# First mixture routed batch by batch, two attention steps' stacks put together on TensorE

## The diff under test

Routing of the first mixture: batch 0 is turned, scored and ranked inside step 11, batch 1 and the feed-forward of batch 2 in the last loop turn, and batches 2 and 3 after it. The feed-forward's norms use fused operations (`scale_shift`), the biases are added by GpSimd ahead of use, the length of a token comes from the variance that the norm has already, and the gain of steps 10 and 11 is applied on VectorE. The centroids are prepared some steps earlier. The shared expert's up products are spread through the chain, and the first group's tokens are taken before the second group's slot rows are made.

Stacks of steps 0 and 12: no store and no load. TensorE multiplies the parts by slices of shifted identities, so that each dimension of each part lands in its row, in three blocks of 32 rows; ScalarE copies each bank of two heads from PSUM into the stack. Their mask row is row 96 in place of row 72; rows 64 and up of the buffer are filled with ones again before it is used for steps 3 and 15. Parts of the diff:

```diff
+BLOCK = 32
+BUILT_ROWS = NPART * BLOCK
+STACK_ROWS = BUILT_ROWS + 1 + NPART
...
+        shifts = sb("shifts", [P, (2 * NPART - 1) * P], BF16)
+        ident_b = shifts[:, (NPART - 1) * P:NPART * P]
...
-        FF_TURN, FF_UP, FF_DOWN, FF_INNER, FF_OUTER, FF_END = 2, (3, 5), 7, 8, 4, 13
+        FF_TURN, FF_UP, FF_DOWN, FF_INNER, FF_OUTER, FF_END = 2, (3, 5), 7, 8, 12, 15
+        CENTROIDS, CENTROIDS_TURNED = 15, 2
+        TURN_FIRST, SCORE_FIRST, ROUTE_FIRST = 4, 6, (8, 9, 10)
+        FF_TURN_LATE, FF_UP_LATE, SCORE_LATE, SHARED_LATE = 1, (3, 12), 13, 14
...
+        BANKS_BUILT = [(0, 0), (0, 1), (1, 0), (1, 1)] + [(c, p) for p in range(2, 8) for c in range(2)]
+        BUILT_FIRST = {SEGMENTS[0][0]: 4, SEGMENTS[1][0]: 10}
+        BUILD_AFTER = {SEGMENTS[0][0]: (1, 3, 5, 7, 9, 11), SEGMENTS[1][0]: (1, 3, 5)}
...
+                if built(n):
+                    return
+                rows = NPART * DH
...
                     if i + 2 < hi:
-                        store_parts(i + 2)
-                        if i + 1 == SEGMENTS[1][0]:
+                        if not built(i + 2):
+                            store_parts(i + 2)
+                        if built(i + 1):
                             send_max(i + 1, 0)
                         load_parts(i + 2)
-                    if lo <= i + 1 < hi and i + 1 != SEGMENTS[1][0]:
+                    if lo <= i + 1 < hi and not built(i + 1):
...
+                if not built(n):
+                    pe.wait_ge(q_resid, n + 1)
+                pe.matmul(psK if built(n) else psA, Wk[:, n // B, :], source(n), start=True, stop=True).then_inc(k_done, 1)
...
+            def build_stacks(n, banks):
+
+                for k in banks:
+                    c, pair = BANKS_BUILT[k]
+                    if c == 0 and k < 2:
+                        pe.wait_ge(q_split, n + 1)
+                    if c == 1 and pair == 0:
+                        pe.wait_ge(k_split, n + 1)
+                    if k >= 4:
+                        pe.wait_ge(stack_put, banks_of(n) + k - 3)
+                    parts = (q_parts, k_parts)[c][:, n % 2, :, :]
+                    for j in range(2):
+                        for part in reversed(range(NPART)):
+                            rows = NPART * DH if part == 0 else BLOCK
+                            at = (NPART - 1 - part) * P + 2 * pair + j
+                            for block in range(NPART):
+                                mm = pe.matmul(psS[BLOCK * block:BLOCK * block + rows, k % 4, j * S:(j + 1) * S],
+                                               shifts[:, at:at + NH * (rows - 1) + 1:NH],
+                                               parts[:, part if c == 0 else block, :], start=part == NPART - 1, stop=part == 0,
+                                               skip_group_check=True)
+                    mm.then_inc(put_together, 1)
...
+                ff_turn(3)
+                ff_up(3, 0)
+                ff_up(3, 1)
+                ff_down(3)
+                shared_up(0)
+                turn_for_router(2)
+                router_logits(2)
+                shared_up(1)
+                turn_for_router(3)
+                router_logits(3)
+                shared_up(2)
+                shared_up(3)
...
+                            if built(i + 2):
+                                build_stacks(i + 2, range(BUILT_FIRST[i + 2]))
+                        if i == FF_LAST - 1 and lo == 0:
+                            if j == CENTROIDS_TURNED:
+                                turn_centroids()
+                            if j == TURN_FIRST:
+                                turn_for_router(0)
+                            if j == SCORE_FIRST:
+                                router_logits(0)
+                        if i == FF_LAST and lo == 0:
+                            if j == FF_TURN_LATE:
+                                ff_turn(FF_INSIDE)
+                            if j in FF_UP_LATE:
+                                ff_up(FF_INSIDE, FF_UP_LATE.index(j))
+                            if j == SCORE_LATE:
+                                turn_for_router(1)
+                                ff_down(FF_INSIDE)
+                                router_logits(1)
...
+                            if built(i + 1) and chunk in BUILD_AFTER[i + 1]:
+                                build_stacks(i + 1, next_banks(i + 1, chunk))
...
+            def put_stacks(n, banks):
+
+                for k in banks:
+                    c, pair = BANKS_BUILT[k]
+                    if c == 0:
+                        act.wait_ge(q_rows_ready, 1 if n < B else 5)
+                    elif n < B:
+                        act.wait_ge(k_rows_ready, 1)
+                    act.wait_ge(put_together, banks_of(n) + k + 1)
+                    act.activation((stackQ, stackK)[c][0:BUILT_ROWS, n % 3, 2 * pair:2 * pair + 2, :],
+                                   psS[:, k % 4, :].rearrange("p (h t) -> p h t", h=2), ACT.Copy).then_inc(stack_put, 1)
...
+            def scale_shift(dst, src, par, gain, shift):
+
+                for t in range(QB):
+                    mm = dve.scalar_tensor_tensor(dst[:, t, :], src[:, t, :], mv[:, par, t, 0:1], gain(t),
+                                                  ALU.subtract, ALU.mult)
+                link(mm)
+                for t in range(QB):
+                    mm = dve.scalar_tensor_tensor(dst[:, t, :], dst[:, t, :], rstd[:, par, t:t + 1], shift(t),
+                                                  ALU.mult, ALU.add)
+                return mm
...
+            def rank_groups(b0, b1, last):
+
+                n, nt, ts = G0 + E0, QB * (b1 - b0), slice(QB * b0, QB * b1)
+                dve.wait_ge(pow_out, 1 + b1)
+                dve.wait_ge(rscore_done, b1)
+                scores = ps[:, m_at["o", FF_LAST - 1, 1 if b0 == 0 else 0] % 3, S:S + nt * n].rearrange("p (t e) -> p t e", t=nt)
+                dve.tensor_tensor(scs[:, ts, :], scores, norm_x[:, 1, ts].rearrange("p (t o) -> p t o", o=1)
+                                  .broadcast_to([P, nt, n]), ALU.mult).then_inc(logits_read, 1)
+                dve.wait_ge(logits_read, masks_made + last)
+                gs, gt, eq = scs[:, ts, 0:G0], g_gt[:, ts, :, :], g_eq[:, ts, :, :]
+                gj = gs.rearrange("p t (o j) -> p t o j", o=1).broadcast_to([P, nt, G0, G0])
+                gi = gs.rearrange("p t (i o) -> p t i o", o=1).broadcast_to([P, nt, G0, G0])
+                dve.tensor_tensor(gt, gj, gi, ALU.is_gt)
+                link(dve.tensor_tensor(eq, gj, gi, ALU.is_equal))
+                low = lower[:, :, :].rearrange("p (o i) j -> p o i j", o=1).broadcast_to([P, nt, G0, G0])
+                link(dve.tensor_tensor(eq, eq, low, ALU.mult))
+                link(dve.tensor_tensor(gt, gt, eq, ALU.add))
+                link(dve.tensor_reduce(g_rank[:, ts, :], gt, AX, ALU.add))
+
+            def rank_experts(b0, b1):
+
+                n, nt, tiles = G0 + E0, QB * (b1 - b0), range(QB * b0, QB * b1)
+                ts = slice(tiles.start, tiles.stop)
+                link(dve.tensor_scalar(g_in[:, ts, :], g_rank[:, ts, :], float(max(1, G0 // 2)), None, ALU.is_lt))
+                dve.tensor_scalar(g_pen[:, ts, :], g_in[:, ts, :], 1e9, -1e9, ALU.mult, ALU.add)
+                es = scs[:, ts, G0:n]
+                link(dve.tensor_tensor(es, es, bias0[:, :].rearrange("p (o e) -> p o e", o=1)
+                                       .broadcast_to([P, nt, E0]), ALU.add))
+                es4 = es.rearrange("p t (g c) -> p t g c", g=G0)
+                sp4 = [nt, G0, E0 // G0]
+                link(dve.tensor_tensor(es4, es4, g_in[:, ts, :].rearrange("p t (g o) -> p t g o", o=1)
+                                       .broadcast_to([P] + sp4), ALU.mult))
+                link(dve.tensor_tensor(es4, es4, g_pen[:, ts, :].rearrange("p t (g o) -> p t g o", o=1)
+                                       .broadcast_to([P] + sp4), ALU.add))
+                for t in tiles:
+                    mm = dve.max(top_v[:, t, :], scs[:, t, G0:n])
+                link(mm)
+                for t in tiles:
+                    mm = dve.max_index(top_i[:, t, :], top_v[:, t, :], scs[:, t, G0:n])
+                link(mm)
+
+            def choose_experts(b0, b1):
+
+                nt, ts = QB * (b1 - b0), slice(QB * b0, QB * b1)
+                nk, ks = nt * K0, slice(QB * b0 * K0, QB * b1 * K0)
+                link(dve.tensor_copy(top_f[:, ts, :], top_i[:, ts, 0:K0]))
+                tf = top_f[:, ts, :].rearrange("p t k -> p (t k)")
+                link(dve.tensor_tensor(hot[:, ks, :], iota_e[:, :].rearrange("p (o e) -> p o e", o=1)
+                                       .broadcast_to([P, nk, E0]),
+                                       tf.rearrange("p (k o) -> p k o", o=1).broadcast_to([P, nk, E0]), ALU.is_equal))
+                hv = hot[:, ks, :].rearrange("p (t k) e -> p t k e", k=K0)
+                ch = w_rows[:, ts, 0:2 * E0].rearrange("p t (c e) -> p c t e", c=2)
```

(116 more changed lines are left out.)

316 lines of the change are left out of this document (151 added, 165 removed).

## The program it belongs to

```python
def mha(q, k, v):                       # 20 times (5 layers x 4 batches)
    scores = einsum('bhqd,bhkd->bhqk', q, k) / sqrt(8)      # masked
    return einsum('bhqk,bhkd->bhqd', softmax(scores), v)

# decoder block ends: x = ln(x + relu(x @ ff_w1 + ff_b1) @ ff_w2 + ff_b2), then x = layernorm(x + block)

def first_mixture(x):                   # 1024 tokens, 32 experts in 8 groups, top 4, capacity 160
    shared = silu(x @ sg) * (x @ su) @ sd
    xn = l2norm(x)
    group_scores  = xn @ l2norm(group_centroids).T
    expert_scores = xn @ l2norm(expert_centroids).T + bias
    # best 4 groups, then best 4 experts within them; gates = softmax(top_scores)
    pos = cumsum(onehot) - 1; keep = pos < capacity
    h = silu(buf @ wg) * (buf @ wu); out_e = h @ wd          # buf: tokens by expert and slot
    return shared + sum(gate * out_e[expert, pos])
```

## Baseline

| what | value |
|---|---|
| time, median of 3 (range) | 734.99 us (733.58 to 739.36) |
| the profiled execution, its span | 738.91 us, 737.2 us |
| PE busy | 596.3 us (81%) |
| DVE busy | 497.0 us (67%) |
| ACT busy | 328.5 us (45%) |
| POOL busy | 197.5 us (27%) |
| mean granted TensorE clock | 0.892 |
| window 270 to 280 us: PE busy, clock | 7.99 us, 0.53 |
| window 300 to 310 us: PE busy, clock | 6.88 us, 0.67 |
| window 410 to 440 us: PE busy, clock | 4.32 us, 0.50 |

### Profiler output for the unedited kernel

The page is one execution under the profiler, slowest core; times in us unless marked ns, Lnnn a source line. Parts: engine busy times, 40 slices in busy tenths (PEclk is TensorE's granted clock), DMA queues, the critical chain, the costliest instruction groups (busy, mean ns, idle before and its releaser), DMA issues.

```text
span 737.2 us, 15137 instructions
## 1 busy us (share of the span) xinstructions
PE 596.3 (81%) x5394; PEld 416.4 (56%) x5394; DVE 497.0 (67%) x1751; ACT 328.5 (45%) x698; POOL 197.5 (27%) x249
## 2 busy tenths in 40 slices
PE   4789999999999876849999035899999986438994
PEld 1556655555555545639999013466655543237993
DVE  3767899998888757773435238777989962674434
ACT  2156656666766642303444013466657664003440
POOL 6111111122221234047650674301111000015402
PEclk9999999999999987678999557899999998556998
DMA  4454554323323270016872144433422221002310
GB/s 108 125 119 126 135 130 102 100 63 75 95 74 77 65 236 3 29 24 150 246 205 47 46 121 110 103 70 84 102 60 73 55 67 36 15 5 60 110 31 28
DMA packets 67020, 64.68 MB, mean 88 GB/s; under 512 B 8105, under 2 KB 61026, under 8 KB 64354
## 3 DMA queue, kind: packets, MB, share of 16 engines
q1 hardware_dynamic: 64018, 57.68, 29.9%
q0 software_dynamic: 2928, 6.04, 3.9%
HBM read 51.14 MB, written 12.06 MB: 86 GB/s over the span
## 4 chain that ended last, share of the span: by engine, by line
PE 47%; DVE 22%; issue 11%; DMA 9%; POOL 5%; ACT 3%; SPq 2%; POOLq 0%; DVEq 0%; ACTq 0%
PE ps L759 5%; DMA stackK<-k_parts_dram 5%; PE ps L780 5%; PE ps L1003 5%; PE ps L737 4%; DVE ps L1468 4%; PE ps L766 3%; PE ps L1017 3%; PE ps L1111 2%; PE ps L1074 2%; POOL arena L2165 2%; PE ps L1085 2%; PE ps L794 2%; DVE mx L1472 2%; DMA stackQ<-mT 2%
## 5 line engine op out<-in xcount | busy, mean ns | idle before, releaser
L1233 ACT ACTIVATE arena<-ps 128x512 f32<-128x512 f32 (+1 forms) x320 | 173.4, 553 | 81.5 <-PE ps L766 69.9
L1472 DVE TENSOR_REDUCE mx<-ps 128x2 f32<-128x256 f32 (+1 forms) x192 | 109.8, 596 | 31.9 <-PE ps L743 25.7
L737 PE MATMUL ps<-stackK,stackQ 73*128 73x256 bf16 (+1 forms) x640 | 119.6, 273 | 13.6 <-DMA stackK<-k_parts_dram 9.8
L759 PE MATMUL ps<-stackQ,stackK 76*128 76x256 bf16 (+1 forms) x640 | 118.9, 268 | 6.1 <-DMA stackQ<-mT 5.9
L1468 DVE CUSTOM_DVE_ANT_0 ps<-ps,given 128x256 f32<-128x256 f32 x256 | 101.0, 451 | 4.6 <-PE ps L737 4.0
L780 PE MATMUL ps<-arena,v_aug 128*32 128x256 f32 (+1 forms) x1280 | 95.5, 372 | 1.9 <-ACT arena L1233 1.1
L737 PEld LDWEIGHTS ps<-stackK,stackQ 73*128 73x128 bf16 x640 | 63.6, 102 | 42.9 <-DMA stackK<-k_parts_dram 11.5
L759 PEld LDWEIGHTS ps<-stackQ,stackK 76*128 76x128 bf16 x640 | 51.2, 100 | 61.0 <-issue 25.7
L2139 POOL TENSOR_TENSOR rstd<-var_eps,neg_half 128x2 f32<-128x2 f32 x36 | 25.3, 703 | 200.7 <-DVE var_eps L1529 200.7
L2150 POOL DMA_INDIRECT slot_rows<-x_dram,tok x40 | 44.1, 1103 | 45.0 <-DVE tok L1740 34.9
L2101 POOL TENSOR_TENSOR q_parts<-q_rest,q_parts 128x256 bf16<-128x256 f32 x20 | 13.4, 669 | 135.7 <-ACT q_parts L1225 135.7
(11 more groups left out here) (301 smaller groups left out, 1105.7 us busy)
## 6 DMA issues: line engine op xcount, KB each, us to landing
stackQ<-q_parts_dram SPq DMA_DIRECT2D x54, 192.0 KB
stackK<-k_parts_dram SPq DMA_DIRECT2D x18, 576.0 KB
q_parts_dram<-q_parts SPq DMA_DIRECT2D x60, 64.0 KB
k_parts_dram<-k_parts SPq DMA_DIRECT2D x20, 192.0 KB, 2.1
slot_y_dram<-y_rows SPq DMA_DIRECT2D x32, 80.0 KB
wg_b<-in_L_ffn_wg SPq DMA_DIRECT2D x8, 256.0 KB, 3.9
wu_b<-in_L_ffn_wu SPq DMA_DIRECT2D x8, 256.0 KB, 4.4
wd_b<-in_L_ffn_wd SPq DMA_DIRECT2D x8, 256.0 KB, 5.3
```

Of the source, the lines that this page charges most:

```text
L737: mm = pe.matmul(psM[:, at % 3, j * S:j * S + kw], stackQ[0:KEY_ROWS, buf, h, qb * P:(qb + 1) * P], stackK[0:KEY_ROWS, buf, h, 0:kw], star ...
L759: mm = pe.matmul(psE[:, at % 3, i * S + q0:(i + 1) * S], stackK[:, buf, h, kb * P:(kb + 1) * P], stackQ[0:ALL_ROWS, buf, h, q0:S], start=n ...
L1233: act.activation(probsT[:, unit % 3, i:i + 2, q0:S], psE[:, at % 3, :].rearrange("p (h q) -> p h q", h=2)[:, :, q0:S], ACT.Exp, scale=SCAL ...
L1472: mm = dve.tensor_reduce(mx[:, qb, h:h + 2], psM[:, at % 3, :].rearrange("p (h k) -> p h k", h=2)[:, :, 0:kw], AX, ALU.max, negate=True)
```

## Forecast, written ahead of the run

Around the first mixture it took a serial chain of short VectorE, TensorE, ScalarE and GpSimd steps as the bound, TensorE mostly at 1.2 GHz. 735 - 14.5 - 1 + 1.5 + 3, rounded to 724 us, range 713 to 736.

## On the chip

Slower: a run takes 2.8% more time than it did.

The changed kernel takes 756.43 us (median of 5 runs, 752.44 to 764.82) where the kernel before takes 734.1 us in the same comparison: a ratio of 1.028, 95% interval 1.0238 to 1.0322. It is slower by 22 us by the medians and by 20.6 us by the ratio, which leaves out one slow execution, the one of 764.82 us. The forecast was 724 us.

The account below looks back on a forecast made before the run.

Parts of the forecast that it names:

- the first mixture's chain would shorten by 14 to 15 us: Routing before the experts: only batch 3's feed-forward and routing of batches 2 and 3 trail attention; positions at 299, from 313.72.
- 1.5 us of extra work in the last steps: Last attention steps: routing products and ranks moved into them would cost back perhaps 1.5 us.
- The ranking of half the rows: First mixture's routing, after batch 3's scores at 291: ranking put at 6.5 us, with positions at 299.
- Both terms around it: Around the ranking: batch 3's scores reached at 291, and 1.5 us lost to work moved into the last attention steps.
- the first token list, taken a group earlier: After the positions, on the path to the experts: taking the list one group earlier gives 1 us more.
- a bank (18 products) costs 0.65 to 0.9 us: Stacks on TensorE: estimated from eight value products in 0.57; 12 of 16 banks between step 0's scores, 8 to 11 us.
- the forecast's bad case: Built steps 0 and 12: a bank costs 1.3 us, by issue rather than columns, losing 7 us more in each.
- step 0's stacks would lose 3 us at the start: Step 0: bank products on TensorE, a shorter maximum's transfer, step 1's loads behind it; 3 us counted lost.
- step 12's stacks would gain nothing: Step 12: the 5.80 load goes, ten banks at a low clock replace it, and GpSimd's gathers hold the chain.
- the root that the forecast named: Step 12: the root at 458.44 in the kernel before, up to which the chain would hang on GpSimd's gathers.
- The way to 744 us: Slower side: 1.3 us a bank and 6 us of routing gain eaten by full steps; slower by over 1%: chance 0.07.

## Review

### Why the prediction was wrong

**The cause.** The change made the kernel 22 us slower (734.1 to 756.4) through the way in which the stacks of steps 0 and 12 are put together. With the old stacks and the new routing the kernel took 732.3 us. The larger part is what the new stacks did to one transfer queue: loading step 1 before sending step 0's maximum, and refilling the rows of ones early, brought 756.4 down to 739.4. So 17 us are the order and the timing of transfers (13 by the ratios to the kernel before). The rest is TensorE's products: with two thirds of the stack products left out as well it took 730.3, another 9 us (11.5 by the ratios). Which part is the larger is not clear of the noise by the times alone; the traces speak for the transfers, as the two orders gave back 21.4 of the 26.1 us lost from step 0 to step 3 and from step 12 to step 15. The routing wins 2 to 3.5 us where 14 were forecast. Together that is -2 + 17 + 9 = 24 for a measured 22, or by the ratios -3.5 + 13.3 + 11.5 = 21.3 for 20.6.

Point by point:

- *That the first mixture's chain would shorten by 14 to 15 us net of nothing but 1.5 us of extra work in the last steps.* The ranking of half the rows was sized rightly: 8.2 us from the last scores to the positions, for 8 forecast. Both terms around it were mis-sized. From the last exponential of step 11 to the positions, 10.3 us went in the changed kernel (9.4 with the new routing and the old stacks), where 14.5 were forecast: the last scores came 29.8 us after that exponential (30.7 with the old stacks), and the forecast put them at 291, 25.6 after its end in the kernel before (265.4). And step 11's own exponentials took 5.0 us longer (4.5 with the old stacks), three times the 1.5 forecast. With the old stacks the trace shows a norm of the feed-forward ahead of the row maxima on VectorE. TensorE then idled 2.7 us where it had idled 1.4, its granted clock from 250 to 260 us was 0.66 where it had been 1.00, and four up products took 2.07 us, the pace of the lower level (1.2 GHz), in place of 1.13. That this order is the reason was not tried. At the end, in the changed kernel, batch 3's down products were done at 309.4 us and its norm began at 312.17, behind batch 1's ranks and batch 2's second norm: another 2.8 us. That was not tried either.
- *That the first token list, taken a group earlier, would give 1 us.* The last operation of the list began 5.3 us after the positions in place of 6.6, but the first expert product came 17.4 us after them in place of 17.6: 0.2 us.
- *That a bank (18 products) costs 0.65 to 0.9 us.* Right for most banks, and by luck: the range was drawn from eight value products in 0.57 us, 71 ns each, which would make 1.28 us for 18. Between step 0's scores 36 products, two banks, took 1.47 us. The first two banks of each built step took 2.57 us, 1.29 a bank, the price of the forecast's bad case; at step 12 the granted clock was 0.50 there.
- *That step 0's stacks would lose 3 us at the start.* This is the step that failed most, by its cost and by the wait it left out: 18.4 us went between the first exponentials of step 0 and step 3. I had seen that step 1's loads would go behind the maximum, and counted only step 0's lateness; I did not follow them to the scores of step 1, which waited 7.2 us. And the refill of the rows of ones had no term at all: it is 1.8 us of VectorE in slot 8 of step 1's turn, but the queue waited for it with step 3's loads, and step 2's maximum then took 7.02 us behind them.
- *That step 12's stacks would gain nothing, because the chain then hangs on GpSimd's gathers.* The number was right up to step 12's own exponentials, which stayed 140 us behind the positions (139.4 and 140.1). The reason was not: with two thirds of the products left out, the root that the forecast named came 138.9 us after the positions in place of 144.1 (140.7 in place of 143.5 with both orders put back). So the products of the ten banks (8.59 us in all) held the chain by 3 to 5 us, and it was luck that this came out near what the load of 5.80 us had cost. Then the same refill, in step 13, had its part in the 7.7 us lost between steps 12 and 15, and refilling early gave 5.9 of them back. The forecast had looked at the built step and not at the step that inherits its buffer.
- *The way to 744 us.* It named the products as the danger, at 1.3 us a bank, and 6 us of the routing gain. Both were real: two thirds of the products took 9 to 11.5 us, and the routing gave some 11 us less than forecast. What it lacked is the queue, and the time ended 12 us above it.

### What to carry to other kernels

When a transfer is taken off a queue, the waits that stay in that queue's program decide what comes out: go through the issuing engine's list entry by entry, with the time at which each wait is met, before counting a gain. A small transfer that the next product needs (here 12 KB) must not stand behind a megabyte, nor a megabyte behind a wait for something small.

A step that leaves a buffer in another state than the others do puts its price on the step that uses the buffer next. Look three steps on, in the stage where the buffer comes round.

Work moved into a full pipeline is not free because its engine has idle shares: look at which operation it stands ahead of. Here 4.5 of 9.4 us were given back in the step that took the work in; that the order did it is read from the trace and not tried.

### What the runs showed of the hardware

Products with 32 or 24 output rows in three different column blocks do run side by side, for the queries with the same part streaming in each block and for the keys with a different one in each: 36 of 256 columns took 1.47 us, 41 ns each, where a pair of score products of 256 columns took 0.22, 110 ns each (27.06 in the chain). That is 2.7 times the rate. The Trainium skill, page "TensorE: Matmul & The Clock Gate", section "Why this matters for your kernels", gives 2.38 for three such tiles of 512 columns; this trace, with 256 columns, is somewhat better than that.

```profile
27.06 0.22 PE ps L806 x2
```

The price of such a bank depends on the clock. At step 12 the first 36 products took 2.57 us at a granted clock of 0.50 (1.2 GHz), 71 ns each, and a bank at 1.00 (2.4 GHz) took 0.66 us, 37 ns each. Timeline of TensorE:

```profile
444.46 2.78 PE L783 MATMUL ps<-q_parts,shifts 128*32 128x256 bf16 x36 [1.01 <-POOL q_parts L2315]
447.03 2.09 PE L783 MATMUL ps<-k_parts,shifts 128*32 128x256 bf16 x36
...
448.95 0.82 PE L783 MATMUL ps<-q_parts,shifts 128*32 128x256 bf16 x18
```

The first 36 products of step 0 took the same 2.57 us (11.27 to 13.84), though the profile's windows show a granted clock of 1.00 there. The case leaves that open.

A transfer of 12 KB issued right behind 1.2 MB of loads took 7.02 us in one place and 6.33 in another.

The granted clock in step 0 differed between kernels whose TensorE does the same there. Between 20 and 30 us it was 1.00 in the changed kernel and 0.71 in the two kernels with early refills and all products. From 10 to 15 us, before it fell, TensorE was busy for 3.87, 3.84 and 3.91 us in the three, and step 0's exponentials began at 35.4 and 38.4 us. Windows of that stretch, the changed kernel and then the kernel with both orders:

```profile
20.00:30.00 10.00, 9.93 (x184) 7.98 (x187) 5.58 (x16) 5.16 (x9) 3.39 (x4) 1.00 0.13 36
```

```profile
20.00:30.00 10.00, 9.14 (x130) 6.87 (x130) 4.01 (x8) 3.57 (x7) 3.37 (x4) 0.71 0.57 147
```

What made it fall was not tried.
